# Two parts of pair products, a diagonal spread on ScalarE, dense inputs on TensorE and unit matmuls in a fused embedding, interaction and tower kernel

### What is the reference?

```python
e = jnp.stack([tbl_f[ids[:, f]] for f in range(26)], axis=1)     # 512 x 26 x 32

def _cin_layer(x_prev, x0, W, b):
    return jnp.einsum('bik,bjk,hij->bhk', x_prev, x0, W) + b[None, :, None]
x1 = _cin_layer(e, e, W1, b1)            # W1: 128 x 26 x 26
x2 = _cin_layer(x1, e, W2, b2)           # W2: 128 x 128 x 26
z = jnp.sum(jnp.concatenate([x1, x2], axis=1), axis=-1)          # 512 x 256
h = jnp.concatenate([z, dense_ctx], axis=1)                      # 512 x 272
h = jnp.maximum(h @ W_top1 + b_top1, 0.0)                        # 512 x 512
h = jnp.maximum(h @ W_top2 + b_top2, 0.0)                        # 512 x 256
y = h @ W_top3                                                   # 512 x 1
```

### What was edited?

The fields are taken in five parts where there were four: family c is cut into 5 and 4 fields, and b into 5 and 3. The products of a and c are formed in two parts with it. ScalarE spreads the fields of a and c over `diag` in every tile, where it did so in tile 0 alone. `layer1` takes the dense inputs as a third group of matmuls in every tile, and ScalarE adds the bias and applies the ReLU chunk by chunk; the products with the dense inputs ahead of the tiles, and VectorE's addition of them, are gone. TensorE multiplies the identity by itself 8 times ahead of the triples of tile 0, and 6 times ahead of those of each later tile. VectorE writes a column of a scratch tile between some of its early operations, and the mixed sums of the weights are taken in three pieces.

```diff
-PARTS = [(0, C0), (C0, B0), (B0, 23), (23, FIELDS)]
-PLACE = {0: (0, 0), 1: (1, 0), 2: (0, N_A), 3: (1, N_C)}
+C1, B1 = C0 + 5, B0 + 5
+PARTS = [(0, C0), (C0, C1), (C1, B0), (B0, B1), (B1, FIELDS)]
+PLACE = [(0, 0), (1, 0), (1, C1 - C0), (0, N_A), (1, N_C)]
...
-        WARM_UP = 16
+        WARM_UP, WARM_UP_TRIPLES, WARM_UP_LOOP = 16, 8, 6
...
             for j in range(FIELDS):
                 at, i = pairs_with(j)
+                if j % 4 == 3:
+                    let_pool_read()
...
             def both_ways(dst, rows, cols):
 
+                let_pool_read()
...
-            hand_over(mixed, cross_a[:, :, OWN_A:CROSS_A].rearrange("h a (c b) -> h b a c", b=N_B)).then_inc(mixed_added, 1)
+            def add_mixed(source):
+
+                mixed = fold2[:, :, SINGLES:ROWS2].rearrange("h b (a c) -> h b a c", c=N_C)
+                for a in range(0, N_A, 3):
+                    last = hand_over(mixed[:, :, a:a + 3, :], source[:, :, a:a + 3, :])
+                return last
...
-            place_fields(0, 1)
-            copy_singles(1)
-            multiply_mixed().then_inc(mixed_ready, 1)
-            multiply_same(1, range(*PARTS[1]))
+            for part in (1, 2):
+                place_fields(0, part)
+                copy_singles(part)
+                last = multiply_mixed(part)
+                multiply_same(part, range(*PARTS[part]))
+            last.then_inc(mixed_ready, 1)
             multiply_late(0)
...
             for n in range(1, TILES):
 
                 dve.wait_ge(pairs_ready, n)
-                if n == 1:
-
-                    dve.wait_ge(diag_shared, 2)
+                dve.wait_ge(diag_shared, 2 * n)
                 place_fields(n, 0)
                 place_fields(n, 1)
 
                 dve.wait_ge(tri_ready, RUNS * (n - 1) + RUNS2)
                 copy_singles(0)
                 copy_singles(1)
-                multiply_mixed().then_inc(mixed_ready, 1)
+                multiply_mixed(1)
 
                 dve.wait_ge(tri_ready, RUNS * n)
                 multiply_same(0, range(*PARTS[0]))
                 multiply_same(1, range(*PARTS[1]))
-                place_diag(0)
-                place_diag(1)
-                add_dense(n - 1)
+                place_fields(n, 2)
+                copy_singles(2)
+                multiply_mixed(2).then_inc(mixed_ready, 1)
+                multiply_same(2, range(*PARTS[2]))
                 multiply_late(n)
...
-            for m in range(TOP1 // P):
-                if m >= len(tower_ps):
-
-                    pe.wait_ge(dense_used, m - len(tower_ps) + 1)
-                nc.tensor.matmul(tower_ps[m % len(tower_ps)][:, 0:(TILES - 1) * P], wt1d_sb[:, m * P:(m + 1) * P],
-                                 dense_sb[:, 0:(TILES - 1) * P], start=True, stop=True).then_inc(dense_ready, 1)
...
                 pe.wait_ge(mixed_ready, n + 1)
                 pe.wait_ge(diag_ready, n + 1)
-                if type(n) is int:
-
-                    pe.wait_ge(diag_shared, 2)
+                pe.wait_ge(diag_shared, 2 * (n + 1))
...
-                parts = range(3) if shared else (1, 2)
-                for part in parts:
+                for part in range(3):
...
+            pe.wait_ge(emb_ready, len(PARTS) - 1)
+            keep_warm(WARM_UP_TRIPLES)
             make_triples(0)
...
                 layer1(n)
                 layer2(n)
                 layer3(n)
+                keep_warm(WARM_UP_LOOP)
                 make_triples(n + 1)
...
-            def share_diag(part):
-
-                first, stop = PARTS[part]
-                act.wait_ge(emb_ready, part + 1)
+            def share_diag(n, first_part, last_part):
+
+                first, stop = PARTS[first_part][0], PARTS[last_part][1]
+                act.wait_ge(emb_ready, n * len(PARTS) + (last_part + 1))
                 spread_diag(nc.scalar.copy, first, stop,
                             emb_t[:, first:stop, :].rearrange("p f s -> p (f s)")).then_inc(diag_shared, 1)
...
-            def hidden1(n):
-
-                act.wait_ge(h1_summed, n + 1)
-                nc.scalar.activation(h1_sb[:].rearrange("p m r -> p (m r)"), h1_sum[:].rearrange("p m r -> p (m r)"),
-                                     ACT.Relu).then_inc(h1_used, 1)
...
+            def hidden1(n, chunks=range(TOP1 // P)):
+
+                act.wait_ge(h1_ready, n + 1)
+                for m in chunks:
                     nc.scalar.activation(h1_sb[:, m, :], h1_ps[:, m * P:(m + 1) * P], ACT.Relu,
                                          bias=bt1_sb[:, m:m + 1]).then_inc(h1_used, 1)
...
             with act.Fori(0, TILES - 1) as n:
+                share_diag(n + 1, 0, 0)
                 copy_z(n)
                 hidden1(n)
                 hidden2(n)
                 copy_y(n)
+                share_diag(n + 1, 1, 2)
                 copy_triples(n + 1)
                 stack(n + 1)
```

More of the change, by code:

```diff
@@ L134, in build @@
         apart = sb("apart", [P, APART])
-        dense_h1 = sb("dense_h1", [P, TOP1 // P, (TILES - 1) * P])
         emb = sb("emb", [P, TILES, FIELDS * EMB])
@@ L145, in build @@
         z_sb = sb("z_sb", [H, 2, P])
-        h1_sum = sb("h1_sum", [P, TOP1 // P, P])
         h1_sb = sb("h1_sb", [P, TOP1 // P, P])
@@ L189, in build @@
         z_ready, z_used = sem("z_ready"), sem("z_used")
-        dense_ready, dense_used = sem("dense_ready"), sem("dense_used")
-        h1_summed = sem("h1_summed")
         h1_ready, h1_used = sem("h1_ready"), sem("h1_used")
@@ L255, in _, with let_pool_read @@
         def _(dve):
+            apart_at = itertools.count()
+            def let_pool_read():
+                at = next(apart_at)
+                nc.vector.memset(apart[:, at:at + 1], 0.0)
             nc.vector.memset(w1q[:], 0.0)
@@ L302, in _ @@
             nc.vector.memset(stacked[:], 0.0).then_inc(zeroed, 1)
[L304 to L309, removed]
             def rows_of(at, n):
@@ L327, in copy_singles, with multiply_mixed @@
                                       in_psum(part, first, stop).rearrange("p (f s) -> p f s", s=SLOTS))
-            def multiply_mixed():
-                shape = [P, N_A, N_C, SLOTS]
+            def multiply_mixed(part):
+                first, stop = PARTS[part]
+                shape = [P, N_A, stop - first, SLOTS]
                 mixed = pairs[:, :, ROWS1 + SINGLES:ROWS].rearrange("p s (a c) -> p a c s", c=N_C)
                 a_rows = in_psum(0, 0, C0).rearrange("p (a s) -> p a s", s=SLOTS).unsqueeze(2).broadcast_to(shape)
-                c_rows = emb_t[:, C0:B0, :].unsqueeze(1).broadcast_to(shape)
-                return nc.vector.tensor_tensor(mixed, c_rows, a_rows, ALU.mult)
+                c_rows = emb_t[:, first:stop, :].unsqueeze(1).broadcast_to(shape)
+                return nc.vector.tensor_tensor(mixed[:, :, first - C0:stop - C0, :], c_rows, a_rows, ALU.mult)
             def place_fields(n, part):
@@ L352, in multiply_late @@
             def multiply_late(n):
-                place_fields(n, 2)
-                place_diag(2)
-                multiply_same(2, range(*PARTS[2]))
                 place_fields(n, 3)
-                place_diag(3).then_inc(diag_ready, 1)
-                multiply_same(3, range(*PARTS[3])).then_inc(pairs_ready, 1)
+                place_diag(3)
+                multiply_same(3, range(*PARTS[3]))
+                place_fields(n, 4)
+                place_diag(4).then_inc(diag_ready, 1)
+                multiply_same(4, range(*PARTS[4])).then_inc(pairs_ready, 1)
             def hand_over(dst, source):
@@ L412, in _ @@
             dve.wait_ge(fold_used, FOLDS)
-            mixed = fold2[:, :, SINGLES:ROWS2].rearrange("h b (a c) -> h b a c", c=N_C)
-            hand_over(mixed, cross_a[:, :, OWN_A:CROSS_A].rearrange("h a (c b) -> h b a c", b=N_B)).then_inc(mixed_added, 1)
+            def add_mixed(source):
[3 more added lines that the diff above has]
+                return last
+            add_mixed(cross_a[:, :, OWN_A:CROSS_A].rearrange("h a (c b) -> h b a c", b=N_B)).then_inc(mixed_added, 1)
             for l in range(N_B):
@@ L418, in _ @@
             dve.wait_ge(mixed_added, 1)
-            hand_over(mixed, cross_c[:, :, OWN_C:CROSS_C].rearrange("h c (a b) -> h b a c", b=N_B)).then_inc(mixed_added, 1)
+            add_mixed(cross_c[:, :, OWN_C:CROSS_C].rearrange("h c (a b) -> h b a c", b=N_B)).then_inc(mixed_added, 1)
             dve.wait_ge(high_added, 3)
@@ L423, in _ @@
             last.then_inc(low_added, 1)
-            place_fields(0, 1)
-            copy_singles(1)
-            multiply_mixed().then_inc(mixed_ready, 1)
-            multiply_same(1, range(*PARTS[1]))
-            multiply_late(0)
[L431 to L440, removed]
+            for part in (1, 2):
[4 more added lines that the diff above has]
+            last.then_inc(mixed_ready, 1)
+            multiply_late(0)
             for n in range(1, TILES):
                 dve.wait_ge(pairs_ready, n)
-                if n == 1:
```

(63 more changed lines are left out.)

### What does the profiler show before the change?

How to read it: one execution, slowest core, us unless ns; L and a number is a source line. 1 busy time by engine, 2 the same in 40 slices (tenths; PEclk the granted TensorE clock), 3 DMA queues, 4 the chain that set the end, 5 groups by cost and what they waited for, 6 DMA issues and landing times. The chain is left out here.

```text
span 181.2 us, 3140 instructions
## 1 busy us (share of the span) xinstructions
PE 148.2 (82%) x1150; PEld 142.3 (79%) x1150; DVE 110.4 (61%) x358; ACT 82.3 (45%) x156; POOL 103.8 (57%) x111
## 2 busy tenths in 40 slices
PE   6999994290299999418999991899999778999984
PEld 6999953290299999417999991789999777999983
DVE  1972999999920099999207999930599993000010
ACT  2166688177025970011579410125891114598021
POOL 5877777777777777777777777777772000000000
PEclk9999995558559999956999998559999969999999
DMA  5961100000000110000001000001000000000000
GB/s 146 377 211 18 13 13 9 11 18 13 14 18 11 15 18 11 15 13 12 18 11 15 14 11 15 14 13 14 11 15 7 0 0 0 0 0 4 0 0 0
DMA packets 5340, 5.06 MB, mean 28 GB/s; under 512 B 2353, under 2 KB 4529, under 8 KB 5330
## 3 DMA queue, kind: packets, MB, share of 16 engines
q0 software_dynamic: 3360, 1.72, 6.1%
q1 hardware_dynamic: 1906, 3.15, 5.0%
q10 hardware_dynamic: 64, 0.07, 0.2%
HBM read 4.93 MB, written 0.00 MB: 27 GB/s over the span
## 5 line engine op out<-in xcount | busy, mean ns | idle before, releaser
L250 POOL DMA_INDIRECT emb<-in_tbl,idx x104 | 102.4, 984 | 32.2 <-issue 31.4
L572 PE MATMUL tri_ps<-diag,pairs 128*99 128x108 f32 (+1 forms) x512 | 57.0, 277 | 8.1 <-DVE diag L217 8.1
L572 PEld LDWEIGHTS tri_ps<-diag,pairs 128*99 128x99 f32 (+1 forms) x512 | 56.3, 189 | 9.2 <-issue 9.2
L736 ACT COPY triples<-tri_ps 99x144 f32<-99x144 f32 (+1 forms) x64 | 41.6, 661 | 22.6 <-PE tri_ps L572 22.6
L320 DVE TENSOR_TENSOR pairs<-emb_t,emb_ps 128x32 f32<-128x32 f32 (+8 forms) x104 | 32.6, 455 | 0.3
L341 DVE STREAM_TRANSPOSE emb_ps<-emb 128x288 f32<-128x288 f32 (+2 forms) x16 | 6.7, 418 | 34.3 <-DMA emb<-in_tbl,idx 34.2
L595 PE MATMUL zh_ps<-triples,fold_t 127*128 127x128 f32 x208 | 24.5, 275 | 0.0
L595 PEld LDWEIGHTS zh_ps<-triples,fold_t 127*128 127x128 f32 x208 | 23.9, 192 | 0.0
L633 PE MATMUL zh_ps<-h_sb,wt_sb 128*128 128x128 f32 x56 | 12.8, 406 | 12.8 <-ACT h_sb L757 12.4
L633 PEld LDWEIGHTS zh_ps<-h_sb,wt_sb 128*128 128x128 f32 x56 | 11.6, 310 | 13.6 <-ACT h_sb L757 12.9
L217 DVE COPY diag<-emb_ps 32x288 f32<-32x288 f32 (+2 forms) x56 | 20.2, 360 | 1.4
(11 more groups left out here) (93 smaller groups left out, 154.4 us busy)
## 6 DMA issues: line engine op xcount, KB each, us to landing
emb<-in_tbl,idx POOLq DMA_INDIRECT x104, 2.4
w_sb<-in_L_rec_W SPq DMA_DIRECT2D x2, 512.0 KB, 5.2
wt_sb<-in_W_top SPq DMA_DIRECT2D x2, 512.0 KB
w_sb<-in_L_rec_W SPq DMA_DIRECT2D x1, 640.0 KB, 7.4
w_sb<-in_L_rec_W SPq DMA_DIRECT2D x1, 338.0 KB, 3.6
idx<-in_ids SPq DMA_DIRECT2D x1, 52.0 KB, 2.2
dense_sb<-in_dense_ctx ACTq DMA_DIRECT2D x1, 32.0 KB, 2.1
wt1d_sb<-in_W_top ACTq DMA_DIRECT2D x1, 32.0 KB, 3.5
```

What stands on the lines that cost most here:

```text
L250: nc.gpsimd.indirect_dma_start(out=emb[:, t, col:col + EMB], out_offset=None, in_=tables[f], in_offset=bass.IndirectOffsetOnAxis(ap=idx[:, ...
L572: last = nc.tensor.matmul(tri_ps[0:rows, run % BANKS, q * width:(q + 1) * width], pairs[:, s, first_row:first_row + rows], diag[:, s, :, t ...
L736: nc.scalar.copy(dst[:, slots], tri_ps[0:rows, run % BANKS, 0:PER_BANK * GROUPS * (THIRD - made)].rearrange("p (s g l) -> p s g l", g=GROU ...
```

### What were the times without the change?

| | before |
|---|---|
| median of 3 runs | 183.97 us (181.2 to 185.15) |
| the profiled execution's own time | 183.03 us |
| its span | 181.2 us |
| TensorE busy, mean granted clock | 148.2 us (82%), 0.878 |
| VectorE busy | 110.4 us (61%) |
| ScalarE busy | 82.3 us (45%) |
| GpSimd busy | 103.8 us (57%) |

### Faster or slower?

Faster: a run takes 3.2% less time than it did.

The changed kernel takes 175.57 us (median of 4 executions, 175.07 to 175.94) against 182.61 us for the kernel before in the same rounds. The ratio is 0.9683 with a 95% interval of 0.9652 to 0.9714: faster by 3.2%. The profiled execution took 175.07 us with a span of 173.3 us, 7.9 us under the span before.

A forecast was written before the change was run, and what follows sets the result against it. It took the stretches between tiles' triples, with TensorE's idle and lowered clock, as the bound. Stretches -3.9, tile 0's triples -2, gathers 1.5 less 1 for extra operations, tail 0.4: about -7, to 177.0 us (173.5 to 181.0).

The forecast's parts named there:

- the largest term: Middle stretch between triples: 3.6 of the 3.98 us that TensorE idles ahead of layer 2 goes.
- The sum with the dense inputs waits in VectorE's queue: Ahead of layer 2, middle stretch: this wait idles TensorE 3.98 us; 3.6 is saved, dense matmuls cost 1.0.
- Six unit matmuls fill part of the wait: Ahead of later tiles' triples: they partly fill the new 3.1 us wait for ScalarE; no separate saving given.
- ScalarE's spread of the diagonal behind the copy of y: Between layer 3 and the triples: family c is spread only after four copies of 0.69 us, adding 3.1 us.
- a way to 185 us: Clock still falls in ScalarE's wait and layer 2, stretches about 20 us each, VectorE adds one in tile 0; slower: 0.03.
- The three stretches: Between one tile's triples and the next: 21.8, 19.7 and 17.2 us become about 18, together -3.9 us.
- VectorE's work behind the last triples: VectorE's own work after the last run of triples: some 15.5 us, so it should not end later.
- The triples of tile 0: First tile's triples, 15.5 us at a clock of 0.83: warmed up they lose about 2 us.
- The allowance of 0.8 us in the last stretch: Last stretch between triples: 0.8 us allowed because field 13 arrives late.
- The 0.4 us in the tail: The work behind the last triples gains 0.4 us.
- The gathers run ahead by 1.5 us: VectorE's freer early phase lets the gathers run 1.5 us ahead.
- 1 us of extra work: VectorE's extra operations in the early phase take about 1 us back from the gathers' lead.

### Why was the prediction right, and where its reasons missed?

The prediction was 177.0 us, 7 us under the 183.97 us measured before, and 175.57 us was measured, 7.0 us under the 182.61 us of the same rounds. That the two 7s agree is in part luck: by the ratio of 0.9683 the gain is 5.7 us, from 181.3. The direction was right and the size near; the cause that it leaned on for the largest term was not the one at work.

**The main cause.** Two things together made the gain. VectorE's new order (the products of a and c in two parts, the diagonal of two families spread by ScalarE) took VectorE off the path from one tile's triples to the next, and the unit matmuls (multiplications of the identity that nothing uses) keep TensorE's clock at 1.00 through the wait that is left. With VectorE's order as before and all else as in the changed kernel, the time was 179.3 us: the last triples waited 2.52 us for VectorE and started 3.3 us later. With the new order and no unit matmuls it was 179.0 us in the fastest of four executions, 3.4 above the changed kernel, and 183.9 to 185.7 in the others. With the unit matmuls alone added to the kernel before, the ratio was 1.0038 (0.9977 to 1.0098), that is nothing: the 1.8 us that the triples of tile 0 gained came back as idle ahead of layer 2, because gathers and VectorE set the pace there. This row of the timeline of before shows that pace, VectorE taking up family c of tile 2:

```profile
96.06 0.49 DVE L341 STREAM_TRANSPOSE emb_ps<-emb 128x288 f32<-128x288 f32 x1 [8.94 <-DMA emb<-in_tbl,idx]
```

It did so at 63.59, 96.06 and 128.57 us, after waits of 8.9 to 10.4 us for a gather, and 32.5 us apart: 26 gathers of 1.25 us each.

**"The sum with the dense inputs waits in VectorE's queue": the wait was real, the cure was another.** The prediction took 3.6 us of idle ahead of layer 2 out of a stretch and paid 1.0 us for dense matmuls on TensorE, as if they bought it. With the dense inputs given back to VectorE, and the new order kept, the kernel took 174.9 us, the same (ratio to before 0.9668, interval 0.9635 to 0.9701). VectorE then waited 1.60 us for layer 1 instead of keeping layer 1 waiting, and layer 2 began at 73.46 us against 73.48. With the dense matmuls and VectorE's order as before, layer 2 waited only 0.46 us, but the idle came back as waits of 3.46, 1.00 and 2.52 us for VectorE ahead of the triples. The queue ahead of the sum was what cost, and the order emptied it. This is the step that failed.

**"Six unit matmuls fill part of the wait": they do more.** The prediction priced ScalarE's spread of the diagonal behind the copy of y, layer 3's result, at 3.1 us, and it is 3.2 us from the end of layer 3 to the triples. It gave the unit matmuls no price of their own in the later tiles. In the profiled execution without them, the slowest, TensorE was idle for 3.16 us ahead of the triples of tile 1, these began at an average clock of 0.63 over 7.2 us and took 15.80 us instead of 13.25; they took as long in the other tiles. With the unit matmuls the idle is 1.64 us and the clock holds at 1.00, 2.4 GHz. No run left out the eight ahead of tile 0 and the six in each later tile apart. The prediction had a way to 185 us (the clock still falls during ScalarE's wait and in layer 2, and the stretches take about 20 us each); three of the four executions without the unit matmuls came to 183.9 to 185.7. That the numbers agree is luck: the stretches stayed at 18.3 us, and the loss was in the triples. The Trainium skill, "TensorE: Matmul & The Clock Gate", section "What's actually happening", says that "the default state is throttled, and activity releases the throttle"; the trace without the unit matmuls agrees, with 0.63 after the idle and 1.00 from 90.0 us on.

**The terms of the sum.** The three stretches were to change by -3.8, -1.7 and +1.6 us; they changed by -3.45, -1.36 and +1.14. In the middle one each term came within 0.2 us: the idle ahead of layer 2 fell by 3.5 us for 3.6, layer 2 by 1.7 for 1.8, layer 3 by 0.6 for 0.5, the dense matmuls cost 1.1 for 1.0. VectorE's work behind the last triples took 14.7 us (61.45 to 76.11) for some 15.5. The triples of tile 0 were to lose 2 us and lost 2.45. The allowance of 0.8 us in the last stretch, for the gather of field 13 coming late, wasn't needed: that stretch is as long as the others, 18.34 us. The 0.4 us in the tail, the work behind the last triples, didn't come: it takes 17.05 us against 17.00. One term was left out, the triples of tile 2, which began at half the clock before (14.80 us at 0.90) and take 13.26 now: 1.5 us that the sum didn't have. That is more than the 0.9 us by which the span fell further than forecast; the other misses take 0.6 back. The span before is that of an execution of 183.03 us, so how much of these 1.5 us other executions of it would lose isn't known.

**"The gathers run ahead by 1.5 us".** They run ahead by 3.2 us at the last one, and it doesn't matter: without the scratch writes, which cause 2.2 of it, the kernel took 175.7 us, the same. The prediction set 1.5 us from this against 1 us of extra work, 0.5 in all; the triples of tile 0 started 0.3 us earlier, and without the scratch writes they started no later, at 48.16 us against 48.23. The margin is not for good: the tiles now take 31.6 us each, and 26 gathers of 1.25 us take 32.5, so in a batch of more tiles the gathers would set the pace again (an estimate from these figures; no run has more than four tiles).

**What each half of the order is worth stays coupled.** The two halves are the products of a and c in two parts and the diagonal spread by ScalarE. With the diagonal spread by VectorE again, and the split kept, the kernel took 174.9 us; with the split undone, and the spread on ScalarE kept, 175.2 us; with both undone 179.3. In the last tile VectorE's last diagonal copy ended at 137.9 us with both halves in place, at 142.5 and 142.4 with one of them, and at 146.0 with neither. Either one brings it forward by about 3.5 us, and that is enough to end at about the time of what else the triples wait for: they started at 143.0, 142.7, 142.8 and 146.3 us.

### What carries over to other kernels?

When one engine's queue carries both the work of this tile and of the next, look at how long the wait is at each tile: waits that differ from tile to tile (6.3, 4.0 and 2.1 us here) can mean that another pace, that of the gathers here, is being caught up with, and a faster step elsewhere may turn into a longer wait. Undo the parts of a change one by one before crediting any of them: of the five parts undone here four could be left out singly at no cost, two of which stand in for each other, and the one that looked least like work, multiplications of the identity, could not. Where a change puts a new wait ahead of TensorE, price the clock behind that wait, not only its length.

### What did the runs show of the hardware?

A gather on GpSimd can be held up by VectorE. In the kernel before, the fourth gather took 2.68 us while VectorE added tensors in one run from 7.05 us on; with scratch writes between those additions it took 0.94. The timelines of GpSimd, before and after:

```profile
7.07 2.68 POOL L250 DMA_INDIRECT emb<-in_tbl,idx  x1 [0.30 <-issue]
```

```profile
7.15 0.94 POOL L247 DMA_INDIRECT emb<-in_tbl,idx  x1 [0.30 <-issue]
```

With the scratch writes taken out of the changed kernel the fifth gather took 1.94 us, against 1.06 with them. Both held gathers ended 0.8 us after the last of these additions (9.75 and 8.93 us; 10.39 and 9.55). Not every such run holds a gather: in the kernel before the third one, at 5.82 us, took 0.95 while VectorE made 26 smaller additions. The Trainium skill, "SBUF — State Buffer", section "SBUF: two separate sides", says that VectorE and GpSimd share one pair of ports, which an operation of VectorE with two inputs in SBUF holds for its whole length against a GpSimd operation that reads SBUF. These rows agree with it so far: the additions read two SBUF inputs, and with scratch writes, which read none, between them the gather was hardly held.

In the profiled executions of kernels with the unit matmuls, an idle of 1.00 to 1.68 us ahead of the triples in the loop left the triples at a clock of 1.00, at 13.25 us; after 2.52 and 3.46 us, with VectorE's order as before, they took 14.91 us at 0.89. Without unit matmuls, in the slowest execution, an idle of 3.14 to 3.16 us was followed by 15.8 us at 0.83. The time of the kernel without unit matmuls ranged over 6.7 us, that of the changed kernel over 0.9 us, in four executions each; why isn't shown. The eight unit matmuls ahead of tile 0 did not always do their work in full: behind them the triples of tile 0 took 13.2 to 14.1 us in the profiled executions.
